# Routing of the last two graphs, three sums and half an aggregate are placed elsewhere in a graph network with a mixture of experts

### What is the reference?

```python
def gnn(x, A, weight, w_ih, w_hh, b_ih, b_hh):
    h = x
    for i in range(3):
        m = einsum('bnd,de->bne', h, weight[i])
        aggr = einsum('bst,bsd->btd', A, m)
        h = gru_cell(aggr, h, w_ih, w_hh, b_ih, b_hh)
    return h

def ffn(x, Wg, bg, W1, b1, W2, b2):
    _, idx = top_k(x @ Wg + bg, 2)          # 8 experts, hidden 256
    mask = one_hot(idx, 8).sum(-2)
    h = gelu(einsum('td,edh->teh', x, W1) + b1)
    y = einsum('teh,ehd->ted', h, W2) + b2
    return einsum('ted,te->td', y, mask)

x = x + gnn(layernorm(x), adj != 0, ...)
x = x + ffn(layernorm(x), ...)
```

### What was edited?

- Routing of graphs 6 and 7 in the stretches: `AT` puts the items in earlier steps, the two halves of "last" and of "result" share a step and use both turning banks, and VectorE makes the normalised rows (`apply`) in place of ScalarE. The tables and pads follow from two steps earlier.
- The two halves of the sum of graph 0 both come after layer 1 of graph 7, the sum of graph 1 after layer 2, the sum of graph 3 behind dense units 0 and 1, the last sum (graph 6) behind units 14 and 15 and its store behind those of graph 7, which are cut into four.
- GpSimd makes the scale of graph 7 before the gathers of graph 3, and that of graph 6 before the scatters of graph 5; scatters of graph 4 are spread in another way over graph 6.
- Of the two half-aggregates of graph 7 that ran ahead of the last tile's second product in the first stretch, one runs behind it.
- `from_ag` of the last chunk runs ahead of the first turn of a stretch; the buffers `xg` are numbered anew, so that the first two tiles wait for the first chunk alone; two tiles of the adjacency are converted one place earlier; the last dense unit takes a free bank for its second half.

```diff
@@ -89,8 +89,10 @@
             order.append(("scores", b - 1, 0))
+    both("last", LAST - 1)
     order.append(("count", LAST - 2, 0))
-    routing(LAST - 1)
+    both("result", LAST - 1)
+    order.append(("scores", LAST - 1, 0))
@@ -237,7 +239,7 @@
         g = [[rt[c][:, :] for c in range(HC)], [zt[c][:, :] for c in range(HC)]]
-        xg = [mem.over(f"xg{i}", [P, CT, P], F32, ("hT_lo1", "hT_hi1")[i // 2], i % 2 * K // 2) for i in range(4)]
+        xg = [mem.over(f"xg{i}", [P, CT, P], F32, ("hT_lo1", "hT_hi1")[i % 2], i // 2 * K // 2) for i in range(4)]
@@ -420,23 +422,34 @@
+        def xg_at(m):
+            if m < STRETCH[1][0]:
+                return m % 4, m // 4 + 1
+            k = (m - STRETCH[1][0]) % 4
+            return k, len(range(k, STRETCH[1][0], 4)) + (m - STRETCH[1][0]) // 4 + 1
...
-        TABLES_AT = {1: 18}
-        RESULT_ROWS_AT = {0: 15, 1: 20}
-        PADS_AT = {1: {19: (0, 1), 20: (2, 3), 21: (4, 5), 22: (6, 7)}}
-        SUMS_AT = {0: ("G", 1), 1: ("F", FIRST_TILE[1] + 1), 2: ("F", FIRST_TILE[1] + 4), 3: ("F", FIRST_TILE[1] + 8),
-                   4: ("D", 0), 5: ("D", 8), 6: ("D", 13)}
-        CONVERT_AT = (5, 6, 7, 8, 9, 10, 11, 14)
-        AT = ({"gates": 0, "places": 2, "last": (3, 4), "norm": 5, "apply": 7, "result": (9, 10), "scores": 12, "count": 16},
-              {"last": (0, 1), "norm": 2, "apply": 4, "result": (5, 6), "scores": 8})
+        TABLES_AT = {1: 16}
+        RESULT_ROWS_AT = {0: 14, 1: 18}
+        PADS_AT = {1: {17: (0, 1), 18: (2, 3), 19: (4, 5), 20: (6, 7)}}
+        SUMS_AT = {0: ("G", 1), 1: ("G", 2), 2: ("F", FIRST_TILE[1] + 4), 3: ("D", 0),
+                   4: ("D", 5), 5: ("D", 11), 6: ("D", 15)}
+        CONVERT_AT = (4, 5, 6, 7, 8, 10, 11, 13)
+        AT = ({"gates": 0, "last": 1, "norm": 2, "places": 2, "apply": 4, "result": 6, "scores": 8, "count": 11},
+              {"last": 0, "norm": 1, "apply": 3, "result": 4, "scores": 6})
...
+        def d_bank(u, t):
+            return BIAS[0] if u + 1 == len(UNITS) and t >= CT // 2 else Y[(u + 1) % 2]
@@ -483,11 +496,12 @@
-                        sp.wait_ge(hn_full, 6 * (LAST + s) - 1 + m % 2)
+                        sp.wait_ge(hn_full, 6 * (LAST + s) - 1 + (m - STRETCH[s][0]) // 2)
                     need(sp, xt_full, m - 3)
+                    k = xg_at(m)[0]
                     for h in range(PARTS):
-                        sp.dma_start(xg[m % 4][:, part(h, ST), :],
-                                     sorted_x[r][bass.ds(row[h], SUB), :].rearrange("(p t) d -> p t d", p=P)).then_inc(xg_in[m % 4], 16)
+                        sp.dma_start(xg[k][:, part(h, ST), :],
+                                     sorted_x[r][bass.ds(row[h], SUB), :].rearrange("(p t) d -> p t d", p=P)).then_inc(xg_in[k], 16)
@@ -547,18 +561,20 @@
                     sp.dma_start(b2_rows[:, :], b2).then_inc(b2_rows_in, 16)
-                for q in [k for k, v in SUMS_AT.items() if v[0] == "F" and v[1] == n - 2 or v == ("G", n - FIRST_TILE[1] + 3)]:
+                for q in [k for k, v in SUMS_AT.items() if v[0] == "F" and v[1] == n - 2 or v == ("G", n - FIRST_TILE[1] + 4)]:
...
                 for q in range(LAST):
-                    if SUMS_AT[q][0] == "D" and SUMS_AT[q][1] // E == c:
+                    if SUMS_AT[q][0] == "D" and SUMS_AT[q][1] // E == c and q < LAST - 1:
                         store(q)
-                sp.wait_ge(d_added, CT * E * (c + 1))
-                sp.dma_start(out.rearrange("b (t p) d -> b p t d", p=P)[LAST, :, CT * c:CT * c + CT, :],
-                             x2_tile(LAST, CT * c, CT)).then_inc(late_stored, 16)
+                for t in range(0, CT, 2):
+                    sp.wait_ge(d_added, CT * E * (c + 1) - CT + t + 2)
+                    sp.dma_start(out.rearrange("b (t p) d -> b p t d", p=P)[LAST, :, CT * c + t:CT * c + t + 2, :],
+                                 x2[:, T * LAST + CT * c + t:T * LAST + CT * c + t + 2, :]).then_inc(late_stored, 16)
+            store(LAST - 1)
...
                 sp.wait_ge(out_stored[p], 16 * ((LAST + 1 - p) // 2))
-            sp.wait_ge(late_stored, 32)
+            sp.wait_ge(late_stored, 64)
@@ -638,15 +654,22 @@
                 for l in range(LAYERS):
+                    if b == LAST - 1 and l == 0:
+                        scatter(b - 2, 0, 2)
...
                         keep(b, l, c)
+                        if b == LAST - 1 and l == 0 and c == 0:
+                            scatter(b - 2, 2, 3)
...
                         input_scale(b + 1)
-                    if b >= 2:
-                        k = 3 if b < LAST - 1 else 4
-                        scatter(b - 2, min(k * l, T), min(k * l + k, T))
+                    if 2 <= b < LAST - 1:
+                        scatter(b - 2, min(3 * l, T), min(3 * l + 3, T))
+                    if b == LAST - 1 and l == 0:
+                        scatter(b - 2, 3, 7)
+                    if b == LAST - 1 and l == 1:
+                        scatter(b - 2, 7, T)
@@ -666,16 +689,13 @@
                 graph(b)
-            scatter(LAST - 2, 0, 4)
             scale(LAST - 1)
-            scatter(LAST - 2, 4, T)
+            scatter(LAST - 2, 0, T)
...
                 gather(q, 0, T)
-            gather(3, 0, 2)
             scale(LAST)
-            gather(3, 2, T)
-            for q in range(4, LAST):
+            for q in range(3, LAST):
@@ -788,11 +808,9 @@
                 i = n - STRETCH[s][0]
-                if i == AT[s]["apply"]:
-                    apply(LATE[s])
                 for c in range(2):
-                    if i == AT[s]["result"][c]:
-                        turned(LATE[s], c, TRF)
+                    if i == AT[s]["result"]:
+                        turned(LATE[s], c, TR[c])
@@ -1052,7 +1070,7 @@
                     for h in range(2):
-                        if SUMS_AT[q] == (kind, at - h):
+                        if SUMS_AT[q] == (kind, at if kind == "G" else at - h):
@@ -1077,7 +1095,7 @@
                     if l == 2:
-                        converts(b, 6)
+                        converts(b, 7)
@@ -1116,7 +1134,6 @@
                         if l == 2 and c == 0:
-                            converts(b, 7)
@@ -1124,7 +1141,7 @@
                     if l < 2:
-                        converts(b, *((1,), (2, 3, 4, 5))[l])
+                        converts(b, *((1,), (2, 3, 4, 5, 6))[l])
@@ -1168,10 +1185,17 @@
                 for c in range(2):
-                    if i == AT[s]["last"][c]:
-                        residual(late, c, TRF)
+                    if i == AT[s]["last"]:
+                        residual(late, c, TR[c])
...
                     norm(late)
+                if i == AT[s]["apply"]:
+                    dve.wait_ge(r_scale, 2 * late + 2)
+                    dve.wait_ge(scattered, 16 * TOP * T * (late - 1))
+                    for t in range(T):
+                        ins = nc.vector.tensor_scalar(xr[late % 2][:, t, :], x2_tile(late, t), r_rstd[:, t:t + 1], r_shift[:, t:t + 1],
+                                                      ALU.mult, ALU.add)
+                    ins.then_inc(r_xr, 1)
@@ -1179,7 +1203,7 @@
                     places(late, TRF)
-                if s == 1 and i == AT[s]["result"][1] + 1:
+                if s == 1 and i == AT[s]["result"] + 1:
@@ -1214,7 +1238,9 @@
                     row = x2_tile(LAST, CT * c2 + t)
-                    nc.vector.scalar_tensor_tensor(out=row, in0=Y[(u + 1) % 2][:, t, :], scalar=sel[:, CT * c2 + t, e:e + 1], in1=row,
+                    if t == CT // 2 and u + 1 == len(UNITS):
+                        dve.wait_ge(d_down, u + 2)
+                    nc.vector.scalar_tensor_tensor(out=row, in0=d_bank(u, t)[:, t, :], scalar=sel[:, CT * c2 + t, e:e + 1], in1=row,
@@ -1272,6 +1298,7 @@
                 totals("D", u)
+            totals("D", len(UNITS))
@@ -1408,9 +1435,9 @@
                         scores(b - 1, TR[0])
+                    from_ag(b, l, 1)
...
                         step(HEAD[b], STRETCH[HEAD[b]][0] - 2)
-                    from_ag(b, l, 1)
@@ -1427,13 +1454,13 @@
                 if there(s, m):
-                    k = m % 2
-                    pe.wait_ge(xg_in[m % 4], 16 * PARTS * (m // 4 + 1))
+                    k, used = xg_at(m)
+                    pe.wait_ge(xg_in[k], 16 * PARTS * used)
...
                     for t in range(CT):
-                        ins = nc.tensor.transpose(XT[turned_at(s, m)][:, P * t:P * t + P], xg[m % 4][:, t, :], ident[:, :])
+                        ins = nc.tensor.transpose(XT[turned_at(s, m)][:, P * t:P * t + P], xg[k][:, t, :], ident[:, :])
@@ -1456,8 +1483,6 @@
                     aggregate(LAST, 0, 0, 0)
-                    pe.wait_ge(g_made, 2 * STRETCH[0][1] - 1)
-                    aggregate(LAST, 0, 1, 0)
@@ -1482,13 +1507,16 @@
                     ins.then_inc(down, 1)
+                if s == 0 and m == STRETCH[0][1] - 1:
+                    aggregate(LAST, 0, 1, 0)
```

(19 more changed lines are left out.)

### What did one profiled run look like?

The page is one execution under the profiler, slowest core; times in us unless marked ns, Lnnn a source line. Parts: engine busy times, 40 slices in busy tenths (PEclk is TensorE's granted clock), DMA queues, the critical chain, the costliest instruction groups (busy, mean ns, idle before and its releaser), DMA issues.

```text
span 671.6 us, 11999 instructions
## 1 busy us (share of the span) xinstructions
PE 636.1 (95%) x3703; PEld 543.8 (81%) x3703; DVE 493.1 (73%) x1287; ACT 344.7 (51%) x744; POOL 338.4 (50%) x337
## 2 busy tenths in 40 slices
PE   6999999999999999999999999999999988797995
PEld 4788788778778878878878778999987778797995
DVE  4768887997898798798798757665756676845554
ACT  4336338337435723823743558686653356572341
POOL 3213322256636636646654760550075766777773
PEclk8999999999999999999999989999999999997999
DMA  9415613112511512412250127585451235644332
GB/s 327 154 56 155 222 63 124 65 54 71 185 44 48 191 56 68 177 51 79 90 154 16 53 67 248 150 245 169 112 146 55 55 91 152 185 130 114 84 98 75
DMA packets 71658, 78.61 MB, mean 117 GB/s; under 512 B 10142, under 2 KB 57644, under 8 KB 71596
## 3 DMA queue, kind: packets, MB, share of 16 engines
q1 hardware_dynamic: 63360, 62.62, 29.7%
q0 software_dynamic: 7168, 14.69, 7.5%
q10 hardware_dynamic: 1068, 0.53, 0.3%
HBM read 56.71 MB, written 21.10 MB: 116 GB/s over the span
## 4 chain that ended last, share of the span: by engine, by line
PE 60%; POOL 13%; DVE 13%; issue 7%; ACT 4%; DMA 2%; DVEq 0%; SPq 0%; POOLq 0%
PE banks L1327 24%; PE banks L1320 19%; POOL got L635 11%; PE banks L1449 5%; PE banks L1481 5%; PE banks L1282 4%; PE banks L1303 2%; PE banks L1436 1%; DVE stats L861 1%; ACT rt L749 1%; POOL sorted_x L616 1%; DVE rt L1107 1%; ACT rt L759 1%; DVE hT L1111 1%; DMA x<-in_x_dram 1%
## 5 line engine op out<-in xcount | busy, mean ns | idle before, releaser
L616 POOL DMA_INDIRECT sorted_x<-xr,rows_now x112 | 113.5, 1013 | 89.2 <-DVEq L969 57.4
L1320 PE MATMUL banks<-A,hN_hi 128*128 128x512 f32 x384 | 153.4, 400 | 0.2
L1320 PE MATMUL banks<-A,hN_lo 128*128 128x512 f32 x384 | 150.2, 391 | 0.0
L603 POOL TENSOR_TENSOR zh<-zt,hT 128x512 f32<-128x512 f32 x42 | 55.0, 1310 | 163.5 <-ACT zt L751 163.5
L635 POOL DMA_INDIRECT got<-sorted_y,slots x112 | 111.4, 995 | 41.9 <-issue 37.8
L1320 PEld LDWEIGHTS banks<-A,hN_hi 128*128 128x128 f32 x384 | 72.4, 188 | 17.2 <-DVE hN_lo L1030 2.8
L737 ACT ACTIVATE ag_hi<-banks 128x512 fp32r<-128x512 f32 x48 | 28.6, 596 | 111.8 <-PE banks L1320 111.8
L1320 PEld LDWEIGHTS banks<-A,hN_lo 128*128 128x128 f32 x384 | 72.3, 188 | 14.3
L1449 PE MATMUL banks<-xT,w 128*128 128x128 f32 x512 | 63.4, 277 | 6.3 <-DVE w L1161 5.7
L1449 PEld LDWEIGHTS banks<-xT,w 128*128 128x128 f32 x512 | 59.9, 192 | 8.3 <-DVE w L1161 7.3
L1327 PE MATMUL banks<-ag_hi,wi_hi 128*128 128x512 f32 x144 | 59.8, 416 | 2.3 <-DVE ag_lo L1075 2.3
(11 more groups left out here) (182 smaller groups left out, 1272.1 us busy)
## 6 DMA issues: line engine op xcount, KB each, us to landing
stage<-in_adj_dram SPq DMA_DIRECT2D x64, 512.0 KB, 4.4
xg<-sorted_x SPq DMA_DIRECT2D x128, 64.0 KB
sorted_y<-yo SPq DMA_DIRECT2D x32, 256.0 KB
out_dram<-x SPq DMA_DIRECT2D x7, 512.0 KB, 3.9
sorted_x<-xr,rows_now POOLq DMA_INDIRECT x112
got<-sorted_y,slots POOLq DMA_INDIRECT x112
sorted_x<-zeros SPq DMA_DIRECT2D x18, 64.0 KB
w_raw<-in_L_ffn_W_dram SPq DMA_DIRECT2D x1, 1024.0 KB, 5.8
```

The costliest lines, as they stand in the source:

```text
L603: nc.gpsimd.tensor_tensor(zh[c][:, :], zt[c][:, :], hidden(l, hT)[:, c, :], ALU.mult).then_inc(zh_done, 1)
L616: nc.gpsimd.indirect_dma_start(out=sorted_x[round_of(b)], out_offset=bass.IndirectOffsetOnAxis(ap=rows_now[:, t, k:k + 1].bitcast(U32), ax ...
L1320: ins = nc.tensor.matmul(AG[c], h[:, t, :], A[b % 2 if b < LAST else 0][:, t, CH * c:CH * c + CH], start=(t == 0 and h is hidden(l, hN_hi) ...
```

### How long did it take before?

| | |
|---|---|
| time, median of 3 | 671.32 us (669.26 to 674.8) |
| the profiled execution's own time | 673.41 us |
| its span | 671.6 us |
| TensorE busy | 636.1 us, 95% |
| VectorE busy | 493.1 us, 73% |
| ScalarE busy | 344.7 us, 51% |
| GpSimd busy | 338.4 us, 50% |

### Faster or slower?

| | before | after |
|---|---|---|
| time, median of 4 | 671.63 us (669.26 to 674.8) | 664.92 us (663.93 to 665.67) |
| the profiled execution's own time | 673.41 us | 664.62 us |
| its span | 671.6 us | 662.9 us |
| TensorE busy | 636.1 us | 633.2 us |
| VectorE busy | 493.1 us | 486.0 us |

The account below looks back on a forecast made before the run. It took the later of GpSimd's gathers and TensorE to bound the kernel; gains of 3 to 6 us and 6 to 8 us (about 1 us more early) became about 8.3 us off 671.6 us: 663.0 us, 80% range 658.0 to 669.0 us.

Parts of the forecast that it names:

- two engines end side by side and the later one decides: End of the span: GpSimd's last gather (663.2 us) and TensorE's last product (662.74 us) nearly tie; only what both lose counts.
- the first gather waits for the stored result of the last tile: GpSimd, end of first stretch: half of 16 products (3.64 us) go behind the last tile, so gathers start about 1.8 us earlier.
- the wait of 4.16 us for graph 0's sum: GpSimd gathers: this wait goes, as both halves of that sum now come after layer 1.
- graph 7's scale would hold the gathers 0 to 2 us: GpSimd, ahead of graph 3's gathers near 567 us: the moved scale was expected to wait 0 to 2 us.
- graph 3's sum another 0 to 2 us: GpSimd, graph 5's gathers: they need this sum, which comes only after dense unit 1; 0 to 2 us more may wait.
- net of 3 to 6 us for the gathers: GpSimd in total: about 6 us of earlier start and lost wait, less possible new waits, claimed as 3 to 6 us gained.
- The rival with 7 us of such waits and stalls: Scale, graph 5's gathers and VectorE stalls add 7 us to unchanged routing: 678.5 us; slower by over 1% had chance 0.05.
- the waits for the selection and the normalised rows: TensorE, graph 7's routing two steps sooner: removes the 3.5 us selection wait and most of the 2.5 us wait for rows.
- about 3 us of lower clock: TensorE, two dense units and the bias: without the wait, 16 products take 1.95 us, not 3.02 us; about 3 us return.
- the 6 to 8 us: TensorE's net gain from lost waits and clock less the 2 us charge, with about 1 us more in the first stretch.
- the 2 us charged for the work on VectorE: Charged against TensorE: VectorE takes over normalised rows of the last two graphs, residuals come in pairs, weight copies are held up.
- The sum: Whole kernel: 3 to 6 us on GpSimd and 6 to 8 us on TensorE, given as 6 to 10 us, about 8.3 us.

### Why was the prediction right in time and direction, with two steps that failed?

The kernel was predicted at 663.0 us (658 to 669 us) and took 664.92 us. The main cause of the gain: the queue of gathers on GpSimd, which ends last after the change, lost its wait for a sum and started earlier, while TensorE, which ran level with it, lost still more waiting and left the way free. With the second half of graph 0's sum alone put back, the gathers waited 6.05 us and the kernel took 672.27 us, 0.999 of the kernel before, although TensorE's last product still came 7.4 us earlier than there.

- That two engines end side by side and the later one decides: right. With 2.7 us more products on TensorE alone the ratio went from 0.9882 to 0.9888 and the end stayed, so TensorE had about that much slack. With graph 7's scores two steps later, TensorE's last product came 7.7 us later and the end 3.7 us later, behind that product; the gathers had moved by 2.7 us too, and the ratio of 0.992 is not clear of 0.9882 by its interval.
- That the first gather waits for the stored result of the last tile, so that it comes 1.8 us earlier with half the products behind that tile: right. With that half-aggregate alone put back ahead, the first gather came 1.8 us later (100.9 us against 99.1 us from the first stretch's first up product) and the ratio rose to 0.9939. Overlooked was how close the queue's own scatters stood: before, the last one for graph 6 starts at 505.25 us and the first gather at 508.35 us, behind 2.14 us of idle time. In the kernel before with only this half-aggregate and graph 0's sum moved, the first gather came 0.61 us behind that scatter, the gathers then waited 3.61 us for graph 1's sum, and the kernel took 671.19 us, 0.9976 of the kernel before. With graph 6 routed early its scatters end at 484.85 us, the queue then idles 19.95 us, and they are out of the way.
- That the wait of 4.16 us for graph 0's sum goes: right, but worth more. With the earlier first gather and the second half of that sum put back, the wait was 6.05 us.
- That graph 7's scale would hold the gathers 0 to 2 us and graph 3's sum another 0 to 2 us: this step failed, neither wait came. The scale starts at 568.78 us, right behind graph 2's last gather, and no gather of the kernel after waits for a sum. So the net of 3 to 6 us for the gathers (about 6 us less 0 to 4 us makes 2 to 6 us) was set too low: the last one starts 8.25 us earlier in the profiles, 7.1 us counted from the first up product. Of these, 2.4 us are the earlier first gather and 4.2 us the wait. The rival with 7 us of such waits and stalls (678.5 us; 671.3 us and 7 us make 678.3 us) did not come either.
- That TensorE saves the waits for the selection and the normalised rows: right. The first dense product came 9.0 us earlier counted from the first up product, and the last 11.6 us; the 6 to 8 us were too low, since waits for tiles' rows went as well, and the 2 us charged for the work on VectorE measured 0.5 us of longer waits for weight copies.
- That about 3 us of lower clock come back with the wait: not shown. In the two profiles the dense phase, from its first product to its last, took 48.3 us instead of 50.9 us, at full clock. But with the sum, the half-aggregate or the scatters put back, none of which brings the wait for the selection back, the clock fell to 0.66 to 0.79 for a stretch of 5 us among the first dense units, and the phase took 50.1 us each time. In the profile of the kernel after, the lower clock (0.69) lies at 555 to 560 us instead, early in the second stretch.
- The sum failed in its logic. Gains of 3 to 6 us on one engine and of 7 to 9 us on the other, with the later end deciding, give the smaller gain, not 6 to 10 us. The total came out by luck: the waits that were charged against the gathers did not come, and their gain was 7.1 us (8.25 us in the profiles).
- Not foreseen: placing scatters ahead of graph 6's zh products costs that graph 1.7 us (58.2 us against 56.5 us between two scores), and the new order at the head of the first stretch gives 3.6 us back in the two profiles: from the scores of graph 5 to the first up product it is 6.6 us instead of 10.2 us, with no wait for rows and no lower clock. The second is read from the traces alone, and part of it is the clock: in the kernel before with two items moved for the gathers, where the lower clock lay behind that product, it was 8.3 us. With the scatters put back the time did not change measurably (0.9871 against 0.9882).

What the shorter routing of graph 7, with gathers free of waits, is worth on its own in the kernel before was not tried.

### What carries over to other kernels?

Where two engines end level, write the end of each as a sum of its own and take the later of the two; a gain on one alone is lost at the other. In a queue that runs in order with many short transfers, ask of each item what releases it, and what would release it next once that is gone: here graph 6's scatters stood 2.1 us ahead of the first gather, and the next graph's sum behind the first one. Cheap tests are to add work to one engine and see whether the end moves, and to count starts from an event that the change does not touch. Check that event too: here a lower clock just ahead of it in one trace and just behind it in another made a move of 1.5 us look like 0.4 us.

### What did the runs show of the hardware that was not expected?

- The gathers of 128 rows ran at a nearly fixed step: in the kernel after 83 of the 112 were busy for 0.94 to 0.96 us, with 0.30 us between them, while the DMA engines were busy 18 to 66% of the stretches of 10 us from 510 to 650 us. The second gather follows the first only after 2.2 us, before (2.21 us) and after (2.20 us) alike.
- With graph 7's scores two steps later, a wait of 3.17 us on TensorE ahead of the dense units was followed by a granted clock of 0.61 in the 10 us in which it lay and 0.70 in the next 10 us; the first dense products then took 3.78 us for 16, against 1.95 us at full clock, and from the first dense product to the last it took 54.0 us. It was 48.3 us in the kernel after and 50.1 us in three variants without that wait. So the price of the clock, 3.9 to 5.7 us, was higher than that of the wait.
- The clock also fell without a wait just ahead of it. With the half-aggregate or the scatters put back, TensorE waited for nothing from 575 to 615 us by the profile, and yet its granted clock was 0.79 and 0.66 from 605 to 610 us. Why was not found.
